# Fetching one of 36 samples by SyncE transfers with register addresses, and moving the tokens' transfers to ScalarE's queue

## The edit

In the tiles whose place in their seven is 1, 3 or 5 (from the fifth tile of all on), GpSimd gathers 35 of the 36 samples. The last is fetched by SyncE: its indices are stored to DRAM a second time as one row per tile, SyncE loads them into registers, 16 at a time, and issues 128 transfers of 512 bytes, one for each pixel, with the table's row taken from a register. DVE waits for them on one of nine semaphores. GpSimd's loop body grows from four tiles to 28, with two such bodies ahead of the loop. The store and load of the tokens move from SyncE's queue to ScalarE's, behind ScalarE's part of the MLP.

```diff
@@ -29,6 +29,10 @@
 SLOTS2 = 7
 CONV_AFTER = 2
 PARTS = ((0, 4), (4, BLK))
+FETCHED = (1, 3, 5)
+TURNS = 3
+LOADS = 16
+IW_STORES = 48
 TABLES = 3
 LEAD = 8
 FIRST = 1
@@ -86,6 +90,7 @@
     table = nc.dram_tensor("column_table", (TABLES * POS * G * PAD, 2 * CG), F32).ap()
     idx_d = nc.dram_tensor("corner_index", (NTOK, GP), U32).ap()
+    last_d = nc.dram_tensor("last_index", (NTOK,), U32).ap()
     wts_d = nc.dram_tensor("corner_weight", (NTOK, GP * CORNERS), F32).ap()
     tok_d = nc.dram_tensor("tokens", (NTOK, C), F32).ap()
@@ -208,6 +213,7 @@
         table_out = [sem(f"table_out{i}") for i in range(2)]
         iw_out = [sem(f"iw_out{i}") for i in range(2)]
         iw_in = sem("iw_in")
+        fetched = {(k, i): sem(f"fetched{k}_{i}") for k in FETCHED for i in range(TURNS)}
         passed = sem("passed")
         table_zeroed = sem("table_zeroed")
         x0_in = [sem(f"x0_in{j}") for j in range(NJ)]
@@ -301,6 +307,8 @@
         idx_ch = idx_d.rearrange("(n j t p) e -> n j p t e", n=N, j=NJ, t=NT)
         wts_ch = wts_d.rearrange("(n j t p) e -> n j p t e", n=N, j=NJ, t=NT)
         idx_t = idx_d.rearrange("(t p) e -> t p e", p=128)
+        last_t = last_d.rearrange("(t o p) -> t o p", o=1, p=128)
+        last_ch = last_d.rearrange("(n j t p) -> n j p t", n=N, j=NJ, t=NT)
         wts_t = wts_d.rearrange("(t p) e -> t p e", p=128)
         x_slot = x_tok.rearrange("(s k p) c -> s p k c", k=BLK, p=128)
         tok_slot = tok_d.rearrange("(s k p) c -> s p k c", k=BLK, p=128)
@@ -338,6 +346,17 @@
             n = [(jj + 2 - par) // 2 for jj in range(NJ)]
             return i * (NT * sum(n)) + NT * sum(n[:j]) + q * n[j]
+
+        def is_fetched(p, t):
+
+            return t % BLK in FETCHED and not (isinstance(p, int) and p * PAIR_TILES + t < RING)
+
+        def fetched_by(p, t):
+
+            p, n, k = p + t // PAIR_TILES, t % PAIR_TILES // BLK, t % BLK
+            i = n % TURNS
+            before = (k < RING and i == 0)
+            return fetched[k, i], p * len(range(i, SLOTS2, TURNS)) + n // TURNS + 1 - before
         def follows(k):
@@ -453,6 +472,9 @@
                     .then_inc(iw_out[j % 2], 16)
                 sp.dma_start(wts_ch[i, j], wts_s[:, j % 2].rearrange("p (t e) -> p t e", t=NT))\
                     .then_inc(iw_out[j % 2], 16)
+                with nc.allow_non_contiguous_dma("one index of a token"):
+                    sp.dma_start(last_ch[i, j], idx_s[:, j % 2].rearrange("p (t e) -> p t e", t=NT)[:, :, GP - 1])\
+                        .then_inc(iw_out[j % 2], 16)
             def first_image():
                 for c in range(NJ):
@@ -462,7 +484,7 @@
                         sp.dma_start(b_fc2[:, :], w["b_fc2"].partition_broadcast(128)).then_inc(tok_out[1], 16)
                         sp.dma_start(lower[:, :], consts["lower"]).then_inc(o_out, 16)
                     fill_table(0, c)
-                sp.wait_ge(iw_out[0], PRIMED + 32)
+                sp.wait_ge(iw_out[0], PRIMED + IW_STORES)
                 for r in range(3):
                     ring_load(0, r)
                 for half in range(2):
@@ -486,7 +508,7 @@
                 store_corners(i, j)
                 if isinstance(i, int) and i == 0 and j == 1:
-                    sp.wait_ge(iw_out[1], PRIMED + 32)
+                    sp.wait_ge(iw_out[1], PRIMED + IW_STORES)
                     ring_load(0, 3)
             def image_ready(i):
@@ -494,7 +516,7 @@
                 for par in range(2):
                     sp.wait_ge(table_out[par], (i + 1) * (STORES * per_parity(par)))
                     sp.sem_inc(passed, 1)
-                    sp.wait_ge(iw_out[par], PRIMED + (i + 1) * (32 * per_parity(par)))
+                    sp.wait_ge(iw_out[par], PRIMED + (i + 1) * (IW_STORES * per_parity(par)))
                     sp.sem_inc(passed, 1)
             def ring_load(p, t):
@@ -525,6 +547,23 @@
                 if t == PAIR_TILES:
                     image_ready(2 * p + 2)
                 ring_load(p, t)
+                if is_fetched(p, t):
+                    fetch_last(p, t)
+
+            def fetch_last(p, t):
+
+                tile_ = p * PAIR_TILES + t
+                done, _ = fetched_by(p, t)
+                for p0 in range(0, 128, LOADS):
+                    _, rows = nc.values_load_multi_w_load_instructions(
+                        last_t[tile_, :, p0:p0 + LOADS],
+                        engines=[mybir.EngineType.SP], min_val=0, max_val=TABLES * POS * G * PAD - 2,
+                        skip_runtime_bounds_check_because="positions are clamped to the padded image")
+                    for k, row in enumerate(rows):
+                        sp.dma_start(ring[p0 + k:p0 + k + 1, bass.ds(tile_ % RING, 1), (GP - 1) * CORNERS:, :]
+                                     .rearrange("p o e c -> p (o e c)"),
+                                     table[bass.ds(row, 2)].rearrange("(o r) d -> o (r d)", o=1))\
+                            .then_inc(done, 16)
             def attention(i, j, h, s, fronts, first, second):
                 if first:
@@ -538,16 +577,8 @@
                     tile(*between)
                 sp.wait_ge(x2_made, FIRST + 2 * s + half + 1)
                 sp.sem_inc(passed, 1)
-                sp.dma_start(tok_slot[s, :, k0:k1], z[:, k0:k1, :]).then_inc(tok_out[half], 16)
                 if not last:
                     load_residual(s + 1, half)
-
-                sp.wait_ge(tok_out[half], PRIMED + s * 16 + 16)
-                sp.sem_inc(passed, 1)
-                if not (isinstance(s, int) and s == 0):
-                    sp.wait_ge(t1_made, FIRST + s * (2 * NT) + NT * (half - 1))
-                    sp.sem_inc(passed, 1)
-                sp.dma_start(tin[:, half], tok_pair[s, half]).then_inc(tok_in[half], 16)
             def experts_front(unit, ahead, third, s, n_att):
                 if ahead:
@@ -597,31 +628,47 @@
             for par in range(2):
                 pool.wait_ge(table_out[par], STORES * per_parity(par))
-            def fill_ring(q, source):
-                for r in range(RING):
-
-                    pool.wait_ge(iw_in, q * (RING * 32) + (r + 1) * 32)
+            GROUP = RING * BLK
+            count = [[0] * GROUP, [0] * GROUP]
+            for first in range(2):
+                for u in range(GROUP):
+                    n = GP - is_fetched(1 - first, u)
+                    count[first][u] = n + (count[first][u - RING] if u >= RING else 0)
+
+            def gathers(q, u):
+
+                if u < 0:
+                    q, u = q - 1, u + GROUP
+                if isinstance(q, int) and q < 1:
+                    return 0 if q < 0 else count[1][u]
+                last = GROUP - RING + u % RING
+                return count[1][last] + (q - 1) * count[0][last] + count[0][u]
+
+            def fill_ring(q):
+                for u in range(GROUP):
+                    t, r = q * GROUP + u, u % RING
+                    tables = TABLES
+                    if isinstance(q, int):
+                        tables = next(n for n in range(1, TABLES + 1) if n == TABLES or (t + 1) * 128 <= n * TOK)
+
+                    pool.wait_ge(iw_in, t * 32 + 32)
                     pool.sem_inc(tile_begun, 1)
-                    for e in range(GP):
+                    for e in range(GP - (is_fetched(0, t) if isinstance(q, int) else is_fetched(1, u))):
                         pool.indirect_dma_start(
                             ring[:, r, e * CORNERS:(e + 1) * CORNERS, :].rearrange("p s c -> p (s c)"), None,
-                            source, bass.IndirectOffsetOnAxis(ap=idx_r[:, r, e:e + 1], axis=0),
+                            table[0:tables * POS * G * PAD], bass.IndirectOffsetOnAxis(ap=idx_r[:, r, e:e + 1], axis=0),
                         ).then_inc(gathered[r], 16)
                         if e == 5:
-
-                            if r:
-                                pool.wait_ge(gathered[r - 1], q * (16 * GP) + 16 * GP)
-                            else:
-                                pool.wait_ge(gathered[RING - 1], q * (16 * GP) + PRIMED)
+                            last = (r - 1) % RING
+                            pool.wait_ge(gathered[last], gathers(q, u - 1) * 16 + (PRIMED if last == RING - 1 else 0))
                             pool.sem_inc(tile_ready, 1)
-
-            ends = [(n + 1) * TOK // 128 // RING for n in range(TABLES - 1)] + [TILES // RING]
-            for n in range(TABLES):
-                with pool.Fori(ends[n - 1] if n else 0, ends[n]) as q:
-                    fill_ring(q, table[0:(n + 1) * POS * G * PAD])
-            pool.wait_ge(gathered[RING - 1], 16 * GP * (TILES // RING) + PRIMED)
+            fill_ring(0)
+            fill_ring(1)
+            with pool.Fori(2, TILES // GROUP) as q:
+                fill_ring(q)
+            pool.wait_ge(gathered[RING - 1], 16 * gathers(TILES // GROUP, -1) + PRIMED)
             pool.sem_inc(tile_ready, 1)
@@ -675,6 +722,13 @@
                 if between:
```

(12 more changed lines are left out.)

## The computation

```python
# layer 0, per image
xp = x @ w_in + b_in
h  = gelu(batchnorm(depthwise_conv3x3(x)))
offset = (h @ w_off + b_off).reshape(N, H, W, GROUP, P, 2)        # GROUP = 4, P = 9
mask   = softmax((h @ w_msk + b_msk).reshape(N, H, W, GROUP, P), axis=-1)
# each of the 36 (group, point) pairs of a pixel reads 4 neighbouring positions of the padded image xp
samp = bilinear_sample(img, iy, ix)
y = einsum('nghwpc,nhwgp->nhwgc', samp, mask).reshape(N, H, W, C) @ w_out + b_out
x = x + gamma1 * layer_norm(y, ln1_g, ln1_b)
x = x + gamma2 * layer_norm(gelu(x @ w_fc1 + b_fc1) @ w_fc2 + b_fc2, ln2_g, ln2_b)
# layer 1
t = x.reshape(B, H * W, C)
q, k, v = (_ln_t(t) @ W for W in (Wq, Wk, Wv))
t = t + softmax(causal(q @ k.T * C ** -0.5)) @ v
probs = softmax(_ln_t(t) @ router_w + router_b)                    # 8 experts, the best 2 kept
t = t + sum over the two of top_p * (_ln_t(t) @ expert_w + expert_b)
```

## Baseline

| what | us |
|---|---|
| time, median of 3 runs (14423.32 to 14431.6) | 14428.66 |
| the profiled execution's own time | 14419.56 |
| its span | 14417.8 |
| PE matmul busy | 4794.7 (33%) |
| DVE busy | 5842.6 (41%) |
| ACT busy | 2501.0 (17%) |
| POOL busy (7056 gathers, 948 ns each, 6687.2 us) | 6709.8 (47%) |
| mean busy share of the DMA engines | 1 tenth in most slices |
| chain that ended last: "another core or an unknown queue" | 43% |
| the same: DVE, PE, "issue" | 22%, 15%, 15% |

### Its profile

How to read it: one execution, slowest core, us unless ns; L and a number is a source line. 1 busy time by engine, 2 the same in 40 slices (tenths; PEclk the granted TensorE clock), 3 DMA queues, 4 the chain that set the end, 5 groups by cost and what they waited for, 6 DMA issues and landing times.

```text
span 14417.8 us, 79385 instructions
## 1 busy us (share of the span) xinstructions
PE 4794.7 (33%) x19600; PEld 3027.7 (21%) x19600; DVE 5842.6 (41%) x11308; ACT 2501.0 (17%) x6281; POOL 6709.8 (47%) x7092
## 2 busy tenths in 40 slices
PE   3223332333423334233342232423334323342335
PEld 1112121212212113111221121211112112221123
DVE  3334334443343433444334343344433434334435
ACT  1011121111211112111121111211112111121113
POOL 5554445444444443544444444354444544435541
PEclk6556666666656666566665666656666556665667
DMA  3111111111111111111111111111111111111110
GB/s 73 49 45 42 39 37 47 42 43 39 38 45 41 43 38 35 48 41 42 39 37 44 43 42 39 37 47 41 42 38 37 45 43 41 39 31 46 45 36 14
DMA packets 671504, 596.93 MB, mean 41 GB/s; under 512 B 381178, under 2 KB 557538, under 8 KB 671104
## 3 DMA queue, kind: packets, MB, share of 16 engines
q0 software_dynamic: 227424, 465.56, 11.9%
q1 hardware_dynamic: 443008, 126.45, 4.0%
q10 hardware_dynamic: 672, 0.24, 0.0%
HBM read 521.75 MB, written 69.97 MB: 41 GB/s over the span
## 4 chain that ended last, share of the span: by engine, by line
another core or an unknown queue 43%; DVE 22%; PE 15%; issue 15%; ACT 3%; DMA 1%; SPq 1%; DVEq 0%; ACTq 0%
DVE y L921 5%; PE bank L1298 4%; PE bank L1330 3%; DVE o L1188 3%; DVE ring L911 2%; PE bank L1307 2%; PE bank L1380 2%; DVE cmax L1007 1%; ACT arena L716 1%; DMA tin<-tokens 1%; PE bank L1282 1%; DVE nwt L825 1%; DVE nwt L827 1%; DVE nwt L829 1%
## 5 line engine op out<-in xcount | busy, mean ns | idle before, releaser
L606 POOL DMA_INDIRECT ring<-column_table,idx_r x7056 | 6687.2, 948 | 7440.4 <-DMA wts_r<-corner_weight 5293.5
L1330 PE MATMUL bank<-v,pT 112*112 112x128 f32 x6496 | 1055.1, 317 | 2000.2 <-ACT pT L727 982.5
L1279 PE MATMUL bank<-ident,xn 112*128 112x112 f32 x224 | 55.3, 402 | 4618.5 <-DVE xn L847 4360.8
L921 DVE TENSOR_REDUCE y<-ring 128x128 f32<-128x4608 f32 (+1 forms) x196 | 1571.5, 8018 | 22.7 <-issue 11.4
L1330 PEld LDWEIGHTS bank<-v,pT 112*112 112x112 f32 x6496 | 971.0, 212 | 2317.3 <-ACT pT L727 1036.0
L972 DVE TENSOR_TENSOR z<-bank,b_fc 128x512 f32<-128x512 f32 (+1 forms) x56 | 35.0, 625 | 3067.0 <-remote 2895.7
L1279 PEld LDWEIGHTS bank<-ident,xn 112*128 112x128 f32 x224 | 37.0, 217 | 4628.0 <-issue 3222.5
L911 DVE TENSOR_TENSOR ring<-ring,bank 128x4608 f32<-128x4608 f32 (+1 forms) x196 | 970.0, 4949 | 81.2 <-remote 46.9
L1007 DVE TENSOR_REDUCE cmax<-arena 112x1 f32<-112x448 f32 (+3 forms) x896 | 503.0, 573 | 1225.4 <-ACT arena L700 865.0
L1298 PE MATMUL bank<-kT,qT 128*112 128x448 f32 (+3 forms) x1792 | 922.1, 614 | 63.5 <-issue 46.6
L682 ACT ACTIVATE xnT<-bank 128x448 f32<-128x448 f32 x56 | 30.5, 545 | 4873.3 <-PE bank L1279 4873.3
(11 more groups left out here) (149 smaller groups left out, 6344.5 us busy)
## 6 DMA issues: line engine op xcount, KB each, us to landing
ring<-column_table,idx_r POOLq DMA_INDIRECT x7056
column_table<-proj SPq DMA_DIRECT2D x196, 112.0 KB
corner_weight<-wts_s SPq DMA_DIRECT2D x56, 252.0 KB
wts_r<-corner_weight SPq DMA_DIRECT2D x196, 72.0 KB
tin<-tokens SPq DMA_DIRECT2D x56, 224.0 KB
out<-o SPq DMA_DIRECT2D x56, 224.0 KB
xin<-in_x SPq DMA_DIRECT2D x49, 224.0 KB
x<-in_x SPq DMA_DIRECT2D x28, 256.0 KB
```

The source lines that it names most:

```text
L606: pool.indirect_dma_start(ring[:, r, e * CORNERS:(e + 1) * CORNERS, :].rearrange("p s c -> p (s c)"), None, source, bass.IndirectOffsetOnA ...
L921: dve.tensor_reduce(y[:, k % BLK % 2].rearrange("p (g c) -> p g c", g=G), ring[:, bass.ds(t % RING, 1)].rearrange("p o (g e) c -> p (o g) ...
L1330: ins = pe.matmul(bank[1][0:TT, 0:C], pT[:, c % 2, t], v[:, NT * c + t], start=(c == 0 and t == 0), stop=(c == j and t == nt - 1))
```

## Forecast, written ahead of the run

The prediction took GpSimd's gathers, which hold up the other engines, to be on the path: 60 us from 84 fewer gathers plus 100 us from the tokens' transfers, about 160 us saved, gave 14,270 us, range 13,980 to 15,000.

## On the chip

Change in run time: +17.0%.

The kernel after takes 16875.9 us (median of 8 runs) against 14428.01 us for the kernel before on the same chip (8 runs): a ratio of 1.1699, 95% interval 1.1686 to 1.1712. That is 2,448 us slower, outside the range that was forecast.

What follows compares the result with a forecast made beforehand.

Steps and rivals of the forecast that it cites:

- the price of a fetched tile on SyncE: SyncE's queue: 128 transfers at 0.67 us are 86 us, with register loads an estimated 110 us for each fetched tile.
- The register loads: SyncE's loads of a fetched tile's indices into registers: without a row, they lift 86 us to an estimated 110 us.
- that fits: SyncE's queue: three fetched tiles per slot of seven make 330 us of the slot's 515 us, so there is room.
- Gathers hold up the other engines: GpSimd's gathers stall the other engines' progress: 84 fewer at 1.19 us are 100 us, six tenths of it 60 us saved.
- The tokens' transfers: Tokens' round trip moved from SyncE's queue to ScalarE's: 100 us saved of the 172.0 us DVE loses there.
- The way to slower that had been named: SyncE's transfers at 1.4 us in gather bursts: 179 us a fetched tile, late ring loads, about 15,300 us; chance of slower 0.35.

## Looking back

### Why the prediction was wrong

**The main cause.** SyncE's queue became the fullest resource of the kernel, and everything that stood behind the fetches in it came late, the loads of the next tiles' indices first of all. A fetched tile holds that queue for 179 us (82 of them 14,661 of 16,871 us), and its waits for other engines fell from 12,309 to 699 us. An index load that used to leave 3 us after DVE had freed the ring buffer left 130 us after it (means over 192 tiles, from the end of the sum on DVE to the issue of the load). GpSimd, which gathers only with those indices, waited 7850.4 us for them instead of 5293.5: 2,557 us more, where the kernel lost 2,448. DVE met the delay ahead of its multiply, where it idled 2524.5 us instead of 81.2. With no tile fetched and the rest of the change kept, the kernel took 0.9924 of before, and GpSimd waited 5263.3 us. That wait went roughly with the time in the other runs too: 5743.3 us and 1.0146 of before with half of the pixels fetched, 5878.7 us and 1.0363 with one tile fetched in seven (5647.4 us and 1.0206 with its fetches in two blocks), 7397.5 us and 1.1346 with all fetches, in two blocks a tile. The granted clock is at most a small part of the loss: it fell from 0.625 to 0.603 of full speed, and PE was busy 98 us longer (4892.7 us instead of 4794.7).

**The step that failed: the price of a fetched tile on SyncE.** The prediction took 0.67 us for a transfer from a stretch without gathers, came to an estimated 110 us a tile and 330 us in a slot (seven tiles) of 515, and concluded that it fits. In quiet stretches that price was right: 0.61 us a transfer. Within gathers a transfer took 3.3 us, and gathers fill more than half of the time (7,056 of them, 1.25 us from one issue to the next, are 8,820 of 14,418 us). Two transfers 2.12 us apart in such a stretch had been seen, and were left out of the sum. With fixed source rows, so that one or two instructions were left where there had been three, a transfer took 1.7 us within gathers on average: half the instructions, half the price. SyncE paid by the instruction there: from 20 us into an unbroken run of gathers on, 1.38 us for a transfer of one instruction, 2.91 us for two, 4.23 us for three, or 1.4 us for each; in the first 10 us of a run a transfer of three took 0.99 us.

The Trainium skill, in "Runtime: NRT & Kernel Launch", section "Instruction fetch mechanics", has a sequencer stream its program by itself, with the cost of crossing from one block of it to the next mostly hidden. This trace does not speak against it: the price came with every instruction and not once a block, and the packets of 8 KB that bring in instructions took 0.47 us outside runs of gathers and 0.46 us from 20 us into them on (medians, kernel after). What the gathers slow instead, no run here shows.

The register loads were the smaller part. Of the prediction's 110 us a tile, 24 us were theirs, which it took from no row; that came out about right. 16 registers took 1946 ns in the middle, 0.12 us for each, eight loads a tile; with the addresses that the loop has to load for them, all instructions of that line took 1,654 us, 20 us a tile.

```profile
L558 SPq TENSOR_LOAD <-last_index x656: 3/1946/2447, 328.8 to 16557.7; - x164
```

This is one source line of the kernel after (least, middle and greatest ns). The section of the Trainium skill named above states some 200 ns a register; the measurement is lower, and it decides.

**A step that was wrong in kind: "that fits".** The sum asked only whether the queue has room. With one tile fetched in seven SyncE's queue had room (8,010 us of waits), and the kernel was still 1.0363 of before, and 4.4% over the one without fetches. SyncE issues in one fixed order: for 155 us nothing else left its queue, GpSimd stood for lack of indices with one gather in 110 us, and then three tiles' indices went out within 6 us. The same fetches in two blocks with an index load between them cost 1.0206. So the length of a block is a part of the price, shown by that pair; it is not all of it: had it been, 0.997 to 1.012 was expected. DVE's new wait for samples that now left later, 273.4 us, may be a part of the remainder, which is not taken apart; nor is it shown why 27 blocks of 131 us cost more than the 82 blocks of 109 us with half of the pixels (4.4% and 2.2% over no fetches). The share of blocking is smaller in the whole change: with its blocks halved it still took 1.1346 of before.

**"Gathers hold up the other engines": right, and too small.** With half of the gathers left out the kernel before took 9333.6 us instead of 14559.07, 1.51 us for each gather, while the prediction counted 0.7 to 1.2 us. Its lower figure was gather time times six tenths, a share that it took from no row. As a share that guess was good: DVE, PE and ACT are all idle in 63% of the gather time of the kernel before. But what a gather is worth does not follow from it. Its 1.19 us from one gather to the next is a count in a window that cuts gathers at its ends; they start 1.25 us apart. By the measured 1.51 us the 82 gathers that the change really removes (the prediction said 84) would be worth an estimated 124 us. This is also why the loss came through undiminished: what makes GpSimd's gathers wait is paid.

**The tokens' transfers: the sign right, the size not.** The prediction counted 100 us for moving them to ScalarE's queue, out of DVE's wait of 172.0 us for them. Moved alone, in a kernel otherwise that of before, they gave 0.9981 (0.997 to 0.9992), 24 us of 14,524; DVE's wait for them fell to 130.2 us there. What the kernel without fetches gained beyond that, about 0.6%, lies in GpSimd's longer loop, in the second index store or in how these act together; they weren't tried one by one.

**The way to slower that had been named** was that stretches full of gathers lift a transfer to 1.4 us, so that a fetched tile costs SyncE 179 us, its queue sets the pace and the index loads come late. That is what happened, but the price of a tile came out by luck: transfers did not take 1.4 us in such stretches (0.99 us in the first 10 us of a run, 4.23 us from 20 us on), and 179 us is the mean of blocks that lie partly in quiet stretches. Its time, 15,300 us, was too low: it took 15,050 us of fetches as the whole of SyncE's work, while 1,511 us of other work in that queue and 699 us of waits come on top of 14,661 us (16,871 less both). The chance for it, 0.35, was too small for a price that rows of the profile already hinted at.

### What to carry to other kernels

Take the price of an instruction from the stretch in which it will run: here a small transfer cost five times as much beside a stream of indirect gathers as in a quiet stretch, and seven times from 20 us into the stream on. Before hanging a long run of transfers on a queue, ask what stands behind it: a block should be shorter than the slack of the next transfer that another engine waits for, even in a queue that waits for half of the time, as here with one tile in seven (8,010 of 14,991 us). And where one engine's stream sets the pace, what feeds that stream must never stand behind something optional.

### What the hardware did that had not been expected

While GpSimd issues indirect gathers, the instructions of the others slow down, and not at once. In SyncE's queue, from 20 us into a run of gathers on, each instruction takes 1.4 us: 1.38 us for a transfer of one, 2.91 us for two, 4.23 us for three. In the first 10 us of a run these are 0.39, 1.01 and 0.99 us, and outside runs 0.39, 0.79 and 0.69 us. DVE shows the same step in the kernel before, in a chain of small operations, outside a run of gathers and 67 us into one (start us, us):

```profile
7035.75 0.16 DVE L829 SCALAR_TENSOR_TENSOR nwt<-nwt,seed 112x4 f32<-112x4 f32 x1
7035.94 0.17 DVE L825 TENSOR_TENSOR nwt<-nwt 112x4 f32<-112x4 f32 x1
...
7140.25 0.17 DVE L825 TENSOR_TENSOR nwt<-nwt 128x4 f32<-128x4 f32 x1 [1.22 <-DVE nwt L829]
7141.65 0.16 DVE L827 TENSOR_TENSOR nwt<-nwt 128x4 f32<-128x4 f32 x1 [1.23 <-DVE nwt L825]
```

They start 0.19 us apart outside the run and 1.40 us apart within it. Over the kernel before, at least one of DVE, PE and ACT was busy for 96% of the first 10 us of the runs of gathers, 71% of the next 10, 40% of the 10 after those, and 13% from 30 us on; a run mostly lasts 45 or 90 us. With half of the gathers most runs last 22 us, and DVE, PE and ACT were all idle in 22% of the gather time instead of 63% (by the overlap of their busy times with the gathers in the two traces). So what a gather costs the kernel can be more than the time of its issue: 1.51 us for each gather left out, where GpSimd issues one every 1.25 us. Two short runs of gathers, with a pause between them, may then cost less than one long run of as many; no run tried that with the number of gathers kept. Which part of the chip the engines share with the gathers was not shown.
